# Four small-vocabulary fields of a recommendation tower: from gathers by GpSimd to one-hot products, with the sums, the top layers and the product pieces recut

## The edit

1. Four fields with a vocabulary of 1000 (6, 23, 26, 30) are no longer gathered. They become the last four of the group S1 (`HOT`, `ORDER`). Their tables lie in SBUF as 8 parts of 125 rows, high and low part side by side. For each pair of these fields, each two tiles (a chunk of 256 rows) and each part, ScalarE computes |id - row| (`hot_distances`, from ids that a DMA repeats over 125 partitions) and relu(1 - that) (`hot_rows`), a one-hot matrix; TensorE multiplies the table part by it (`hot_sources`, into `o_ps`). ScalarE copies the result to `et_hot`, a DMA doubles it, TensorE turns it back (`hot_values`) and ScalarE puts it into `vt` (`hot_met`). So 36 gathers for a tile instead of 40.
2. The halving additions go; all six classes take 32 transposes: 200 for a tile.
3. The top layers are computed for each tile (128 columns).
4. `a_of` and `multiply` work in pieces of 512 columns (50 for a tile) in three banks instead of 1024 columns in two. In a slot TensorE does one piece, the eight sums, a transpose if due, the second piece, then the hot and top-layer products.
5. Buffers: `raw` holds six groups (not ten), `hl` one group (not two), `et` three, `z_ps` two classes, `zt` one tile; the ids come in quarters.
6. The offsets of all steps are new.

```diff
+HOT = (6, 23, 26, 30)
-HALVED = (1, 2, 4)
-HI_AT = [-8, -6, -2, 2, 9]
-T_AT = [-7, -5, -1, 3, 10]
-COPY_AT = [-6, -4, 0, 4, 11]
-V_AT = [-5, -4, 2, 5, 12]
+HI_AT = [-9, -7, -2, 2, 8]
+T_AT = [-8, -6, -1, 3, 9]
+COPY_AT = [-7, -5, 0, 4, 10]
+V_AT = [-5, -4, -1, 3, 11]
+HOT_AT = [[-23 + 3 * k for k in range(PARTS)], [1 + 2 * k for k in range(PARTS)]]
+HOT_FIRST = [-9 + k for k in range(PARTS)]
+R_AT = [[16, 17], [18, 19], [20, 21], [22, 23], [26, 27], [30, 31], [32, 33]]
+R_FIRST = [[26, 26], [27, 27], [28, 28], [29, 29], [30, 30], [31, 31], [32, 33]]
...
                 for g in range(GROUPS):
-                    if t >= 2:
-                        pool.wait_ge(l_split, GROUPS * (t - 2) + g + 1)
-                        pool.wait_ge(v_ready, GROUPS * (t - 2) + g + 1)
-                    for f in range(GROUP * g, GROUP * g + GROUP):
+                    q = GROUPS * t + g
+                    if q >= RAWS:
+                        pool.wait_ge(l_split, q - RAWS + 1)
+                        pool.wait_ge(v_ready, q - RAWS + 1)
+                    for i in range(GROUP_SIZE[g]):
...
+            def hot_sources(c, p, k):
+                unit = PARTS * (2 * c + p) + k
...
+                pe.wait_ge(hot_ready, unit + 1)
+                for i in range(2):
+                    of = table[0:PART, 2 * p + i, k].rearrange("p s e -> p (s e)")
+                    last = mm(o_ps[0:64, i, :], of.bitcast(F32R),
+                              hot[0:PART, unit % HOT_RING, i, :].bitcast(F32R),
+                              start=k == 0 and i == 0, stop=k == PARTS - 1, skip_group_check=True)
+                last.then_inc(hot_read, 1)
...
             for n in range(FIRST, LAST):
                 if 0 <= n < END:
-                    a_of(n)
+                    a_of(2 * n)
                 for t, k, places, count in sums_at(n):
                     sums_of(t, k, places, count)
                 for t, g in groups_at(n, T_AT):
                     sources(t, g)
+                if 0 <= n < END:
+                    a_of(2 * n + 1)
+                for c, p, k in hot_at(n):
+                    hot_sources(c, p, k)
...
+            def hot_distances(c, p, k):
+                unit = PARTS * (2 * c + p) + k
+                act.wait_ge(hot_ids_in, 16 * (2 * c + p + 1))
...
+                if unit >= HOT_RING:
+                    act.wait_ge(hot_read, unit - HOT_RING + 1)
+                copy(hot[0:PART, unit % HOT_RING].bitcast(F32R), hot_ids[0:PART], ACT.Abs,
+                     bias=rows_sb[0:PART, k:k + 1]).then_inc(hot_distance, 1)
+            def hot_rows(c, p, k):
+                unit = PARTS * (2 * c + p) + k
+                act.wait_ge(hot_distance, unit + 1)
+                of = hot[0:PART, unit % HOT_RING]
+                copy(of.bitcast(F32R), of, ACT.Relu, bias=1.0, scale=-1.0).then_inc(hot_ready, 1)
...
+            for i in range(HOTS):
+                act.dma_start(table_in[:, i], tables[GATHERED + i].rearrange("(k p) e -> p k e", p=PART)).then_inc(tables_in, 16)
...
+                if n == -W_AHEAD + 1:
+                    act.wait_ge(tables_in, 16 * HOTS)
+                    copy(table[0:PART, :, :, 0, :].bitcast(F32R), table_in, ACT.Copy).then_inc(table_high, 1)
...
                 if 0 <= n < END:
-                    multiply(n)
-                    s = n % SLOTS
-                    if CLASS_OF[s] in HALVED and s == CLASS_END[CLASS_OF[s]]:
-                        add(n)
+                    multiply(2 * n)
+                    multiply(2 * n + 1)
```

More of the change, by code:

```diff
@@ L35 @@
 CLASS_END = [3, 7, 11, 15, 19, 23, 24]
-ROWS = [120, 128, 128, 120, 128, 128, 112]
+ROWS = [120, 128, 120, 128, 128, 128, 112]
 BUF_OF = [0, 1, 0, 1, 0, 1, 2]
-HALVED = (1, 2, 4)
[L41 to L65, removed]
+OWN, CROSS = (0, 2), (1, 3, 4, 5)
@@ L106 @@
 END = TILES * SLOTS
-LAST = END + Y_AT + 1
+LAST = END + Y_AT - SLOTS + 1
 def groups_at(n, at):
@@ L125, in sums_at, with rows_gathered, build @@
     for k in range(CLASSES):
[L126 to L132, removed]
-    return out
-HALVED_BEFORE = [sum(h < k for h in HALVED) for k in range(CLASSES)]
+        count = 8 if k == 6 else EMB
+        for i, at in enumerate(SUM_AT[k]):
+            if (t := tile_at(n, at)) is not None:
+                out.append((t, k, range(count * i // len(SUM_AT[k]), count * (i + 1) // len(SUM_AT[k])), count))
+    return out
+def rows_gathered(q):
+    return 16 * sum(GROUP_SIZE[r % GROUPS] for r in range(q % RAWS, q + 1, RAWS))
 HELD_BEFORE = [4 - CLASSES, 5 - CLASSES, 0, 1, 2, 3, 6 - CLASSES]
-def build(nc, ids, tables, w, dense, w1, b1, w2, b2, w3, ident, out):
+def build(nc, ids, ids_hot, tables, w, dense, w1, b1, w2, b2, w3, ident, pick, rows, out):
     with ExitStack() as ctx:
@@ L249, in _ @@
-            sp.wait_ge(y_out, 16 * CHUNKS)
+                for p in range(PAIRS):
+                    if (c := chunk_at(n, HOT_COPY_AT[p])) is not None:
+                        hot_sources_of(c, p)
+                if (t := tile_at(n, DENSE_AT)) is not None:
+                    dense_of(t)
+                if (t := tile_at(n, Y_AT)) is not None:
+                    result_of(t)
+                if (t := tile_at(n, SLOTS - 1)) is not None and t % QUARTER == 0 and 0 < t < TILES - QUARTER:
+                    ids_of(t // QUARTER + 1)
@@ L346, in top2, with top3 @@
+            def top2(t, half):
+                if half == 0:
+                    pe.wait_ge(h1_ready, t + 1)
+                for k in (2 * half, 2 * half + 1):
+                    for o in range(O2):
+                        last = mm(h_ps[:, o, :], w2_sb[:, k, P * o:P * o + P], h1_sb[:, k, :],
+                                  start=k == 0 and o == 0, stop=k == O1 - 1, skip_group_check=True)
+                if half:
                     last.then_inc(top2_done, 1)
-            def top3(c):
-                pe.wait_ge(h2_ready, c + 1)
+            def top3(t):
+                pe.wait_ge(h2_ready, t + 1)
@@ L429, in relu1, with relu2 @@
+            def relu1(t):
+                act.wait_ge(z_read, CLASSES * (t + 1))
+                for o in range(O1):
+                    last = copy(h1_sb[:, o, :], h_ps[:, o, :], ACT.Relu, bias=b1_sb[:, o:o + 1])
                 last.then_inc(h1_ready, 1)
-            def relu2(c):
-                act.wait_ge(top2_done, c + 1)
+            def relu2(t):
+                act.wait_ge(top2_done, t + 1)
                 for o in range(O2):
```

524 lines of the change are left out of this document (321 added, 203 removed).

## What the kernel has to compute

```python
e = stack([tbl_f[ids[:, f]] for f in range(40)], axis=1)   # 2048 x 40 x 32
vi, vj = e[:, I, :], e[:, J, :]                            # the 780 pairs i < j
z = einsum('bke,kef,bkf->bk', vi, W, vj)                   # 2048 x 780
h = concatenate([z, dense_ctx], axis=1)                    # 2048 x 796
h = maximum(h @ W_top1 + b_top1, 0)                        # 512
h = maximum(h @ W_top2 + b_top2, 0)                        # 256
y = h @ W_top3                                             # 2048 x 1
```

## Where the time went without the edit

| | |
|---|---|
| median of 3 runs | 926.12 us (923.81 to 926.41) |
| the profiled execution's own time | 924.57 us |
| its span | 922.8 us |
| mean granted TensorE clock (share of 2.4 GHz) | 0.939 |
| busy: TensorE, VectorE, ScalarE, GpSimd | 705.1, 632.4, 265.4, 672.1 us |

### One profiled run, no edit

How to read it: one execution, slowest core, us unless ns; L and a number is a source line. 1 busy time by engine, 2 the same in 40 slices (tenths; PEclk the granted TensorE clock), 3 DMA queues, 4 the chain that set the end, 5 groups by cost and what they waited for, 6 DMA issues and landing times.

```text
span 922.8 us, 11745 instructions
## 1 busy us (share of the span) xinstructions
PE 705.1 (76%) x4512; PEld 606.9 (66%) x4512; DVE 632.4 (69%) x569; ACT 265.4 (29%) x530; POOL 672.1 (73%) x644
## 2 busy tenths in 40 slices
PE   0156888988589775988679886897759886698877
PEld 0145767876578664877568765786648775687666
DVE  2489796877758595776848676585957759486780
ACT  2543413232221323322132322213222321333301
POOL 6777777777777777777777777777777777777500
PEclk9997997999899997999979997999979999799999
DMA  6785512111121211121121121212111121211100
GB/s 174 180 196 124 154 31 48 35 37 37 37 47 25 47 35 37 36 47 38 23 48 35 38 45 25 49 24 47 35 36 36 41 43 24 48 35 37 34 11 1
DMA packets 70135, 47.94 MB, mean 52 GB/s; under 512 B 15032, under 2 KB 66496, under 8 KB 69952
## 3 DMA queue, kind: packets, MB, share of 16 engines
q1 hardware_dynamic: 49024, 36.59, 15.7%
q0 software_dynamic: 20480, 10.53, 7.6%
q10 hardware_dynamic: 576, 0.07, 0.1%
HBM read 26.15 MB, written 0.01 MB: 28 GB/s over the span
## 4 chain that ended last, share of the span: by engine, by line
POOL 70%; issue 21%; PE 4%; DMA 2%; DVE 1%; ACT 1%; POOLq 0%; ACTq 0%; DVEq 0%
POOL raw L260 70%; DMA raw<-tbl_d,ids_sb 2%; PE h_ps L334 1%; PE z_ps L313 1%; DVE prod L510 1%; PE a_ps L293 1%; PE h_ps L343 0%; DMA ids_sb<-ids_d 0%; PE t_ps L276 0%; ACT vt L404 0%; ACT et L395 0%; DVE hl L480 0%; ACT hl L386 0%; ACT h_sb L428 0%; DVE prod L524 0%
## 5 line engine op out<-in xcount | busy, mean ns | idle before, releaser
L260 POOL DMA_INDIRECT raw<-tbl_d,ids_sb x640 | 671.9, 1050 | 198.6 <-issue 193.5
L293 PE MATMUL a_ps<-w_sb,et 128*128 128x512 f32 (+4 forms) x1152 | 319.2, 389 | 59.9 <-DVE prod L504 30.6
L510 DVE TENSOR_TENSOR prod<-a_ps,vt 128x1024 f32<-128x1024 f32 x256 | 306.4, 1221 | 81.4 <-PE a_ps L293 61.2
L313 PE MATMUL z_ps<-id_sb,prod 128*128 128x128 f32 (+1 forms) x2304 | 323.1, 282 | 0.0
L313 PEld LDWEIGHTS z_ps<-id_sb,prod 128*128 128x128 f32 (+1 forms) x2304 | 280.3, 145 | 32.2 <-issue 4.3
L293 PEld LDWEIGHTS a_ps<-w_sb,et 128*128 128x128 f32 x1152 | 184.0, 203 | 95.9 <-DVE prod L504 41.7
L276 PE MATMUL t_ps<-id_sb,hl 128*128 128x128 f32 x320 | 59.3, 315 | 153.0 <-DVE hl L480 93.2
L504 DVE TENSOR_TENSOR prod<-a_ps,vt 128x896 f32<-128x896 f32 (+1 forms) x128 | 144.5, 1153 | 39.3 <-PE a_ps L293 36.7
L386 ACT ACTIVATE hl<-raw 128x256 fp32r<-128x256 f32 x80 | 33.3, 416 | 473.6 <-DMA raw<-tbl_d,ids_sb 473.5
L276 PEld LDWEIGHTS t_ps<-id_sb,hl 128*128 128x128 f32 x320 | 39.2, 156 | 168.0 <-DVE hl L480 148.1
L480 DVE TENSOR_TENSOR hl<-raw,hl 128x256 fp32r<-128x256 f32 x80 | 33.7, 422 | 123.9 <-ACT hl L386 123.8
(11 more groups left out here) (20 smaller groups left out, 123.6 us busy)
## 6 DMA issues: line engine op xcount, KB each, us to landing
et<-et SPq DMA_DIRECT2D x160, 128.0 KB, 2.6
w_sb<-w_d SPq DMA_DIRECT2D x80, 128.0 KB, 3.2
raw<-tbl_d,ids_sb POOLq DMA_INDIRECT x640, 2.4
w_sb<-w_d SPq DMA_DIRECT2D x20, 112.0 KB, 3.4
w_sb<-w_top_d SPq DMA_DIRECT2D x1, 1792.0 KB, 8.4
w_sb<-w_top_d SPq DMA_DIRECT2D x1, 512.0 KB, 10.2
ids_sb<-ids_d SPq DMA_DIRECT2D x1, 320.0 KB, 3.3
zt<-dense_d SPq DMA_DIRECT2D x8, 16.0 KB
```

The costliest lines, as they stand in the source:

```text
L260: pool.indirect_dma_start(out=raw[:, t % 2, f, :], out_offset=None, in_=tables[f], in_offset=bass.IndirectOffsetOnAxis(ap=ids_sb[:, t, f:f ...
L293: last = mm(a_ps[:, n % 2, column:column + width], et[:, ET_BUF[j // GROUP], j % GROUP, :].bitcast(F32R), w_sb[:, at:at + width].bitcast(F ...
L313: last = mm(z_ps[0:rows, bank, k % 4, :], of, id_sb[:], is_transpose=True, start=e == 0, stop=e == count - 1, skip_group_check=True)
L510: last = tt(prod[:, BUF_OF[k], :, column:column + 32].rearrange("p e (j i) -> p j e i", j=2), a.rearrange("p (j e i) -> p j e i", j=2, e=EMB),
```

## Expected

Gathers bound the kernel before; afterwards gathers (833) and TensorE (833.6) balance. 833.6 plus 7 for tables and 6 for clock gives span 847, plus 1.8 around it 848.5: forecast 849 us, range 832 to 885.

## Measured

The edit saved 9.2% of the run time.

The changed kernel takes 841.18 us (839.29 to 841.73), before it was 926.26 in the same comparison; ratio 0.9083, interval 0.9062 to 0.9104. The forecast was 849, range 832 to 885. The profiled execution has a span of 839.5 us and a mean granted clock of 0.996, where before had 0.939.

What follows compares the result with a forecast made beforehand.

Steps and rivals of the forecast that it cites:

- What bounds before: Kernel before: GpSimd's 640 gathers set the pace at 1.353 us each, 54.1 us a tile; TensorE second at 39.
- the two that I called equal: Two sums for the changed kernel's span: 833 us by the gathers, 833.6 by TensorE.
- gathers alone: Whole kernel: tables in by 20 us and the clock stays up, so gathers set the time, 835 us; chance 0.20.
- TensorE for one tile: TensorE's work after the change: 46.6 to 47.2 us a tile, plus 0.85 of waits, taken as 47.9.
- the slower rival: Top layers: 128-column float32 records cost 0.216 us like 256-column ones, 56.1 us a tile, span 970; chance 0.05.
- The clock: TensorE's granted clock: 20 us lost in all at 0.97, nothing at 1.0; 6 us taken.
- The rival with 882 us: TensorE's clock: short waits between pieces keep the mean at 0.94, costing 40 us in all; chance 0.17.
- The tables: Start, ScalarE waiting for the four tables: there at 10 to 55 us, 28 taken, 7 us added to the span.
- Split of B2: Start, slot 2 of tile 0: at 52.6 us before, some 7 us later with tables in at 28.
- Tile 0's end: Tile 0 ends at 100 us before the 7 for tables; SyncE's DMAs, two or more slots ahead, cost nothing.
- The start: Tile 0 takes 100 us, plus 7 for the tables; tile 1's first products near 107.
- the last tile and the tail: End of the kernel in the TensorE sum: tile 15 takes 45 us, what follows it 14.5.

Runs made afterwards that it cites:

- the tables' edit: Changed kernel with the four tables laid out in device memory so that a partition's eight rows are one 1 KB run; 836.96 us, ratio 0.9035.
- the late top weights: Changed kernel with the load of W_top1 and W_top2 issued behind the DMA that doubles the second one-hot pair; 834.10 us, ratio 0.9019.

## Review

### Why the prediction was right, and what in it was not

The range and the sign were right, and the forecast lies 8 us high. Point by point:

- *What bounds before:* right as to the engine. Wrong as to its price, the term of the sum that was mis-sized: "Nothing in the shape of one changes, so the price stays 1.353" is the step that failed. The rows under it gave a median of 0.944 and a largest of 2.935 us, and I took the mean from start to start without asking what the long ones met. Nor is the rest beyond 0.944 issue time, as I wrote: issue is 193.5 / 640 = 0.30, and the mean gather is busy for 1.050. The kernel without additions shows 1.259. The consequence for the decomposition is large: of 85 us, 62 come with the additions alone, an edit that I costed only as more work for TensorE. For the total it mattered little, and that was luck, since after the change TensorE sets the pace at nearly the time that the wrong price gave: the two that I called equal are 47.2 (TensorE) and 45.1 (gathers) us a tile.
- *The rival "gathers alone" (835)* was therefore priced wrongly: by 1.25 they would have ended near 4.4 + 571 x 1.25 + 4.6 + 52 = 775.
- *TensorE for one tile:* 46.6 to 47.2 of work and 0.85 of waits, I took 47.9; measured 47.2. The 128-column float32 record costs (1.95 - 0.28) / 15 = 0.11 us, 0.28 being about one record's own length. That is 0.109 to 0.117 as taken, and closes the slower rival. Only the waits are smaller than I counted: in its windows TensorE does not idle.
- *The clock:* 6 us taken, 0.996 granted. After 100 us only the window with the end of tile 0 and the first part of tile 1 is lower, 0.93. The rival with 882 us carried the clock of a kernel that idles in each tile over to one that does not.
- *The tables:* 28 us taken, and converted at 27.7, but for another reason. I priced the transfer. It was the issue, 17.6 us on ScalarE's queue, which kept the first pair weights waiting (24.7 us, 6.7 before); the conversion stands behind these and did not wait for the transfer. Where the issue is short, the transfer does show, at 20.6 us. Split of B2 59.5 forecast, 61.4 measured.
- *Tile 0's end:* not foreseen was the DMA of the second one-hot pair behind 2.3 MB of top weights: 4.0 us idle and a stretch at lower rate after it. I had put SyncE's DMAs at nothing, "two or more slots ahead of their use", without the transfers queued ahead. Without it, 6 us less.
- *The start:* tile 1 began at 118.2 instead of 107, 11 us late, although 7 us for the tables were in the sum. With the tables' edit it begins at 114.4, with the late top weights at 110.3, with both at 104.5.
- So the total came out near by terms that cancel: tile and clock too dear by 14 x 0.7 + 6 = 16 us, the last tile and the tail by 2.5 (59.5 taken, 839.5 - 782.46 = 57.0 measured), the start too cheap by 11. That leaves the 7 us by which the span was over-forecast.

### What to carry to other kernels

A mean duration is not a price: where the median is 0.94 and the largest 2.9, find what runs beside the long ones, since removing it may be worth more than the change's main part. An edit that takes work from an idle engine can be the best of all, if that work holds up the bound engine. An engine that never waits is not the bound for that: it is the bound when others wait for it, and with a buffer between them a slower engine can use up its lead to the end of the program. And once the bound engine never idles, everything in the start-up counts in full: look at issue times of many-row DMAs and at large loads queued ahead of small urgent ones.

### What the runs showed of the hardware

- A VectorE operation with both inputs in SBUF (128 x 2048 float32, 2.29 us) delays a gather by GpSimd that begins during it: all 46 such gathers of the kernel before last 1.94 to 2.94 us instead of 0.94 and end 0.81 to 0.83 us after it. A gather already under way when it begins is not delayed (44 of them, 0.94 or 0.95), and products with one input in PSUM delay none. The Trainium skill, "SBUF — State Buffer", section "Who interferes with whom", lists it among the practical consequences: an operation of VectorE with two SBUF inputs contends with a GpSimd instruction that reads SBUF. These traces agree, for a gather whose ids lie in SBUF: its mean falls from 1.050 to 0.954 us when the additions go, 640 x 0.096 / 48 = 1.3 us of busy time for each addition. That the shared read interface is the cause was not tested apart.
- The price belongs to the addition, not to the gather: one addition a tile raised the mean over 36 gathers from 0.960 to 1.003 us, 1.5 us for an addition of 2.29, where three in a tile of 40 gathers cost 1.3 each.
- Issuing a DMA of 1000 runs of 128 bytes held ScalarE's queue 4.4 us, one of 125 runs of 1 KB 0.9 us, though part of the difference came back in the next issues (3.7 and 1.9 us instead of 1.9 and 0.5).
- The granted clock fell from 1.00 to 0.50 while TensorE idled for 4.0 us, and eight sums right after took 1.7 us instead of 0.88.
- A DMA of 128 KB issued 1.8 us behind loads of 1.8 and 0.5 MB on the same queue took 8.5 us to land, against a median of 2.4 us for its kind.
